# Group attention of a decoder kernel: batches overlapped as a pipeline, and both row tiles of a batch in one instruction

## The edit

Each engine's list for this stage is put in another order. TensorE projects batches 0 and 1 first, and in iteration b it builds the context of batch b, does the tail, the output projection of batch b - 1 and the transpose of q, then the early projections, then the projection of batch b + 2, and last the masked context product and the result's transpose of batch b. VectorE and ScalarE follow in the same order. The instructions that took one tile each take both tiles of a batch, over two neighbouring PSUM banks or both tiles in SBUF: the maximum, the subtraction, the exponential, the move of v, the sum, the reciprocal, the division, and the three steps of the output.

```diff
@@ -194,8 +194,8 @@
         elif layer == "L3a":
             for b in range(B):
                 put(layer, b, ("qT", b))
-                put(layer, b, ("ot", b, 0))
-                put(layer, b, ("wo", b))
+                put(layer, b + 0.5, ("ot", b, 0))
+                put(layer, b + 1, ("wo", b))
                 put(layer, b + 2, ("tail", b))
     order, bank_of, behind = {}, {}, {}
     n, last = 0, [-1, -1]
@@ -317,6 +317,7 @@
         mhalf = sb("mhalf", [P, 2])
         rsum = sb("rsum", [P, 2, 32])
         rrec = sb("rrec", [P, 32])
+        peaks3 = sb("peaks3", [P, T, 32])[:, :, :]
         peak = sb("peak", [P, 2, 2])
         total = sb("total", [P, 4, 2])
         share = sb("share", [P, 4, 2])
@@ -444,6 +445,8 @@
 
         def rel_bias(r, kt):
             return qz[:, 2048 * (r % 2) + 1024 * kt:2048 * (r % 2) + 1024 * kt + 1024]
+
+        both_qkv = score_banks[0].rearrange("p (t c) -> p t c", t=T)
 
         def h_state(b):
             return qz[:, 1536 + 256 * (b % 2):1792 + 256 * (b % 2)]
@@ -1260,19 +1263,18 @@
                 elif layer == "L3a":
                     for b in range(-1, B + 2):
                         if b + 1 < B:
-                            for t in range(T):
-                                n = T * (b + 1) + t
-                                qk3, va3 = qk3s[:, (b + 1) % 2], va3s[:, (b + 1) % 2]
-                                act.wait_ge(s_sub, n + 1)
-                                a_.activation(qk3[:, t, :], qk3[:, t, :], ACT.Exp).then_inc(s_ex3, 1)
-                                if b >= 1:
-
-                                    act.wait_ge(s_ctx3, b)
-                                copy(va3[:, t, 0:128], psS[t][:, 256:384]).then_inc(s_v3, 1)
+                            qk3, va3 = qk3s[:, (b + 1) % 2], va3s[:, (b + 1) % 2]
+                            act.wait_ge(s_sub, b + 2)
+                            a_.activation(qk3, qk3, ACT.Exp).then_inc(s_ex3, 1)
+                            if b >= 1:
+
+                                act.wait_ge(s_ctx3, b)
+                            copy(va3[:, :, 0:128], both_qkv[:, :, 256:384]).then_inc(s_v3, 1)
+                        moves(layer, b)
                         if 0 <= b < B:
                             for i in range(3):
                                 keep_early("L3x", 3 * b + i)
-                        moves(layer, b)
+                        moves(layer, b + 0.5)
 
 
         @block.tensor
@@ -1395,7 +1397,7 @@
                     for t in range(T):
                         ins = across(m[:, P * t:P * t + P], h_state(b)[:, P * t:P * t + P])
                 elif kind == "qT":
-                    pe.wait_ge(s_sm3, 2 * b + 2)
+                    pe.wait_ge(s_sm3, b + 1)
                     for t in range(T):
                         ins = across(m[:, P * t:P * t + P], qk3s[:, b % 2, t, 0:128])
                 elif kind == "gate":
@@ -1870,27 +1872,31 @@
                         fills(layer, s)
                 elif layer == "L3a":
                     def project(b):
+                        if b:
+
+                            pe.wait_ge(s_v3, b)
                         for t in range(T):
-                            if b:
-                                pe.wait_ge(s_v3, T * (b - 1) + t + 1)
                             mm(psS[t][:, 0:384], xT(layer)[:, S * b + P * t:S * b + P * t + P], w(layer, "wqkv"),
                                start=True, stop=False)
                             row_bias(psS[t][:, 0:384], "L3a_bqkv", 0, 384).then_inc(s_qkv, 1)
 
                     project(0)
+                    project(1)
                     for b in range(B + 2):
-                        if b + 1 < B:
-                            project(b + 1)
                         if b < B:
-                            for i in range(3):
-                                project_early("L3x", 3 * b + i)
-                            pe.wait_ge(s_sm3, T * (b + 1))
-                            pe.wait_ge(s_v3, T * (b + 1))
+                            pe.wait_ge(s_sm3, b + 1)
+                            pe.wait_ge(s_v3, b + 1)
                             for t in range(T):
                                 ins = mm(psT[0][:, 0:129], qk3s[:, b % 2, t, 128:256], va3s[:, b % 2, t, 0:129],
                                          start=t == 0, stop=t == 1)
                             ins.then_inc(s_ctx3, 1)
                         fills(layer, b)
+                        if b < B:
+                            for i in range(3):
+                                project_early("L3x", 3 * b + i)
+                        if b + 2 < B:
+                            project(b + 2)
+                        fills(layer, b + 0.5)
 
 
         @block.vector
@@ -2573,51 +2579,55 @@
                     link(v.memset(va3s[:, :, :, 128:130], 1.0))
                     groups = lambda z: z.rearrange("p (g e) -> p g e", e=8)
 
-                    def softmax_groups(b):
-
-                        qk3 = qk3s[:, b % 2]
-                        for t in range(T):
-                            n = T * b + t
-                            dve.wait_ge(s_qkv, n + 1)
-                            if b >= 2:
-
-                                dve.wait_ge(s_ctx3, b - 1)
-                                dve.wait_ge(s_side_full, order[(layer, ("qT", b - 2))] + 1)
-                            link(v.tensor_reduce(rrec[:, :], groups(psS[t][:, 0:256]), AX.X, ALU.max))
-                            tt(groups(qk3[:, t, :]), groups(psS[t][:, 0:256]),
-                               rrec[:, :].unsqueeze(2).broadcast_to([P, 32, 8]), ALU.subtract).then_inc(s_sub, 1)
-                            dve.wait_ge(s_ex3, n + 1)
-                            link(v.tensor_reduce(rrec[:, :], groups(qk3[:, t, :]), AX.X, ALU.add))
-                            link(v.reciprocal(rsum[:, 0, :], rrec[:, :]))
-                            tt(groups(qk3[:, t, :]), groups(qk3[:, t, :]),
-                               rsum[:, 0, :].unsqueeze(2).broadcast_to([P, 32, 8]), ALU.mult).then_inc(s_sm3, 1)
-
-                    def outputs(b):
+                    def subtract_peaks(b):
+                        dve.wait_ge(s_qkv, T * (b + 1))
+                        if b >= 2:
+
+                            dve.wait_ge(s_ctx3, b - 1)
+                            dve.wait_ge(s_side_full, order[(layer, ("qT", b - 2))] + 1)
+                        scores = both_qkv[:, :, 0:256].rearrange("p t (g e) -> p t g e", e=8)
+                        link(v.tensor_reduce(peaks3, scores, AX.X, ALU.max))
+                        tt(qk3s[:, b % 2].rearrange("p t (g e) -> p t g e", e=8), scores,
+                           peaks3.unsqueeze(3).broadcast_to([P, T, 32, 8]), ALU.subtract).then_inc(s_sub, 1)
+
+                    def divide_by_sums(b):
+                        both = qk3s[:, b % 2].rearrange("p t (g e) -> p t g e", e=8)
+                        dve.wait_ge(s_ex3, b + 1)
+                        link(v.tensor_reduce(peaks3, both, AX.X, ALU.add))
+                        link(v.reciprocal(rsum[:, :, :], peaks3))
+                        tt(both, both, rsum[:, :, :].unsqueeze(3).broadcast_to([P, T, 32, 8]), ALU.mult).then_inc(s_sm3, 1)
+
+                    def mask_context(b):
 
                         dve.wait_ge(s_ctx3, b + 1)
                         ctx_ps = psT[0]
                         tt(groups(cm3[:, 0:128]), groups(ctx_ps[:, 0:128]), hmask[:, :].unsqueeze(2).broadcast_to([P, 16, 8]),
                            ALU.mult)
                         ts(cm3[:, 128:144], hmask[:, :], ctx_ps[:, 128:129], None, ALU.mult).then_inc(s_cm3, 1)
+
+                    def outputs(b):
                         dve.wait_ge(s_num3, b + 1)
-                        for t in range(T):
-                            o = psT[1][:, 144 * t:144 * t + 144]
-                            link(v.reciprocal(rrec[:, 0:16], o[:, 128:144]))
-                            link(tt(groups(ol3[:, t, :]), groups(o[:, 0:128]),
-                                    rrec[:, 0:16].unsqueeze(2).broadcast_to([P, 16, 8]), ALU.mult))
-                            ins = tt(ol3[:, t, :], ol3[:, t, :], qk3s[:, b % 2, t, 0:128], ALU.add)
-                        ins.then_inc(s_ol3, 1)
+                        o = psT[1][:, 0:288].rearrange("p (t c) -> p t c", t=T)
+                        rec = rrec[:, 0:32].rearrange("p (t h) -> p t h", t=T)
+                        link(v.reciprocal(rec, o[:, :, 128:144]))
+                        link(tt(ol3.rearrange("p t (h d) -> p t h d", d=8), o[:, :, 0:128].rearrange("p t (h d) -> p t h d", d=8),
+                                rec.unsqueeze(3).broadcast_to([P, T, 16, 8]), ALU.mult))
+                        tt(ol3, ol3, qk3s[:, b % 2, :, 0:128], ALU.add).then_inc(s_ol3, 1)
 
                     for b in range(-1, B + 1):
                         if b + 1 < B:
-                            softmax_groups(b + 1)
+                            subtract_peaks(b + 1)
```

(10 more changed lines are left out.)

## The computation

```python
def _L3_attn_ref(x, Wq, bq, Wk, bk, Wv, bv, Wp, bp):
    N_HEAD = 16
    B, T, C = x.shape
    H = N_HEAD
    d = C // H

    def proj_heads(W, b):
        h = x @ W.T + b
        return h.reshape(B, T, H, d).transpose(0, 2, 1, 3)
    q = proj_heads(Wq, bq)
    k = proj_heads(Wk, bk)
    v = proj_heads(Wv, bv)
    q = jax.nn.softmax(q, axis=-1)
    k = jax.nn.softmax(k, axis=-1)
    k_sum = k.sum(axis=-2, keepdims=True)
    D_inv = 1.0 / (q * k_sum).sum(axis=-1, keepdims=True)
    context = jnp.einsum('bhnd,bhnv->bhdv', k, v)
    out = jnp.einsum('bhqd,bhdv->bhqv', q, context)
    out = out * D_inv + q
    out = out.transpose(0, 2, 1, 3).reshape(B, T, C)
    return out @ Wp.T + bp

x = x + _L3_attn_ref(_layernorm(x, axis=-1), ...)
x = x + _L3_xattn_ref(_layernorm(x, axis=-1), ctx_768, ...)
```

## The kernel as it stood

| | before |
|---|---|
| median of 3 runs | 2515.43 us |
| the profiled execution's own time | 2515.02 us |
| its span | 2513.1 us |
| TensorE busy | 2152.1 us (86%) |
| VectorE busy | 1499.8 us (60%) |
| ScalarE busy | 1193.3 us (47%) |
| GpSimd busy | 839.9 us (33%) |

### Profiler output for the unedited kernel

How to read it: one execution, slowest core, us unless ns; L and a number is a source line. 1 busy time by engine, 2 the same in 40 slices (tenths; PEclk the granted TensorE clock), 3 DMA queues, 4 the chain that set the end, 5 groups by cost and what they waited for, 6 DMA issues and landing times. The chain is left out here.

```text
span 2513.1 us, 49175 instructions
## 1 busy us (share of the span) xinstructions
PE 2152.1 (86%) x16557; PEld 1628.5 (65%) x16557; DVE 1499.8 (60%) x4113; ACT 1193.3 (47%) x3534; POOL 839.9 (33%) x1531
## 2 busy tenths in 40 slices
PE   5999799996897797998997999799966999992597
PEld 4666577774676575887775666588844677762364
DVE  3777456565436565675565777588855566555423
ACT  2777456562234563222675788322222666550132
POOL 2334555332661342233111666100000443330254
PEclk9999899998899898998897999799977999995698
DMA  5000000001120001001000000000000020000012
GB/s 185 2 1 2 1 3 5 4 5 70 42 63 15 1 1 57 1 1 31 2 3 2 2 2 1 1 1 1 1 1 1 1 95 17 3 5 2 16 40 79
DMA packets 28310, 48.25 MB, mean 19 GB/s; under 512 B 4785, under 2 KB 21633, under 8 KB 26817
## 3 DMA queue, kind: packets, MB, share of 16 engines
q1 hardware_dynamic: 22948, 34.63, 4.1%
q0 software_dynamic: 5120, 10.50, 1.4%
HBM read 36.72 MB, written 8.42 MB: 18 GB/s over the span
## 5 line engine op out<-in xcount | busy, mean ns | idle before, releaser
L800 POOL TENSOR_SCALAR prob<-prob,share 128x256 f32<-128x256 f32 x640 | 294.2, 478 | 442.9 <-DVE share L2322 442.9
L1032 ACT ACTIVATE prob<-psS,peak 128x256 f32<-128x256 f32 x640 | 294.2, 472 | 226.6 <-DVE peak L2303 226.6
L2303 DVE TENSOR_REDUCE peak<-psS 128x2 f32<-128x512 f32 x320 | 206.2, 686 | 183.7 <-PE psS L1442 183.5
L1285 PE MATMUL psT<-ident,prob 128*128 128x128 f32 x2048 | 292.6, 285 | 0.3 <-ACT probT L929 0.3
L1285 PEld LDWEIGHTS psT<-ident,prob 128*128 128x128 f32 x2048 | 227.9, 144 | 90.9 <-issue 79.5
L694 POOL TENSOR_TENSOR rstd<-ve,mhalf 128x2 f32<-128x2 f32 x104 | 72.9, 701 | 600.6 <-DVE ve L1929 600.5
L929 ACT ACTIVATE probT<-psT 128x512 f32<-128x512 f32 x240 | 145.2, 605 | 10.3 <-PE psT L1285 7.7
L1442 PE MATMUL psS<-qz 64*128 64x256 f32 x896 | 127.0, 402 | 5.8 <-ACT prob L1032 5.8
L1032 ACT ACTIVATION_READ_ACCUMULATOR prob<-psS,peak 128x1 f32 x640 | 129.7, 203 | 0.0
L2322 DVE RECIPROCAL share<-total 128x2 f32<-128x2 f32 x320 | 52.2, 163 | 116.8 <-ACT prob L1032 116.7
L2329 DVE COPY probT<-psT 128x512 f32<-128x512 f32 x160 | 110.0, 688 | 2.0 <-PE psT L1285 1.7
(11 more groups left out here) (564 smaller groups left out, 5477.4 us busy)
## 6 DMA issues: line engine op xcount, KB each, us to landing
wA<-in_L0f_up SPq DMA_DIRECT2D x1, 2048.0 KB, 16.5
wA<-in_L0f_down SPq DMA_DIRECT2D x1, 2048.0 KB, 21.0
wA<-in_L0f_b SPq DMA_DIRECT2D x1, 2048.0 KB, 7.5
wA<-in_L3f_gate SPq DMA_DIRECT2D x1, 2048.0 KB, 9.1
wA<-in_L3f_up SPq DMA_DIRECT2D x1, 2048.0 KB, 13.6
wA<-in_L3f_down SPq DMA_DIRECT2D x1, 2048.0 KB, 18.1
wB<-in_L1f_w SPq DMA_DIRECT2D x3, 512.0 KB, 8.9
wA<-in_L2f_gate SPq DMA_DIRECT2D x1, 1152.0 KB, 5.5
```

Of the source, the lines that this page charges most:

```text
L800: ins = g_.tensor_scalar(z, z, share[:, 2 * (g % 2) + i, t:t + 1], 1.0, ALU.mult, ALU.mult)
L1032: ins = a_.activation(prob[:, 2 * (g % 2) + i, 256 * t:256 * t + 256], psS[i][:, 256 * t:256 * t + 256], ACT.Exp, bias=peak[:, i, t:t + 1] ...
L1285: return nc.tensor.transpose(out_, in_, ident[:, :])
L2303: v.tensor_reduce(peak[:, i, :], psS[i][:, :].rearrange("p (t k) -> p t k", t=T), AX.X, ALU.max, negate=True).then_inc(s_pair_max, 1)
```

## Measured

The kernel now needs 1.4% less time.

The changed kernel takes 2479.98 us (median of four runs, 2470.18 to 2485.64) against 2514.57 us before: a ratio of 0.9858, with a 95% interval of 0.9838 to 0.9879. That is about 35 us less, clearly faster and just outside the range on its fast side.

What follows compares the result with a forecast made beforehand. A chain of dependent steps per batch was taken to bound the fourth block's group attention; 21 us from the shorter period, plus 2 us at the first batch, less 1 us at the last, gave 2492 us, 8 times in 10 between 2481 and 2505.

Steps and rivals of the forecast that it cites:

- The mechanism: Fourth block's group attention: a dependent chain of 13.29 us a batch bounds it, no engine full; other batches' work fills the holes.
- the size of TensorE's work in a batch: Group attention of the fourth block: TensorE's work, 9.2 us a batch before, was estimated at 8 to 9 us after.
- a period of 10.3 us: Group attention, per batch: TensorE's work plus its wait gives about 10.3 us, so 7 x 3.0 = 21 us saved.
- the clock rise: TensorE in the group attention: fewer pauses lift the granted clock from 0.80, within the estimate of 8 to 9 us.
- TensorE's wait for the outputs: Each batch of the group attention: TensorE still waits for VectorE's fused output step, about 1.2 us.
- its strongest way to slower: ScalarE's output-projection move behind the next batch's fused exponential serialises waits: 14 us a batch, kernel about 2520 us; slower: 0.03.
- The start: First batch of the group attention: no longer behind early projections, it may give 2 us more.
- the end: Last batch of the group attention: its output step behind three early projections gives about 1 us back.
- Fusing: VectorE's softmax and outputs: half the instructions, so its 7.0 us a batch falls by about 1 us.

## Afterwards

### Why the prediction was right in its direction and too small

**The main cause: the engines' lists, reordered together, wait less for each other in turn.** The stage, which is the last block's group attention, went from 121.7 to 88.4 us, 33.3 of the some 35 us gained. With the new order alone and one instruction per tile it takes 93.6 us, with the fused instructions alone in the old order 110.5 us. In the middle, between the first and the last mask step, VectorE's idle time fell from 43.7 to 19.7 us. TensorE's waits fell there from 27.9 to 15.6 us, and its busy time by another 18.5 us, as its granted clock stayed at 1.00 where it had been 0.80. The order works only as a whole: with VectorE's list alone put back, the stage takes 118.0 us, and with VectorE's list alone made new, 128.1 us.

**The mechanism was right.** The prediction said that a chain of dependent steps bounds each batch, that no engine is full, and that other batches' work goes into the holes. VectorE's waits for projection, context, exponential and inverse deviation, 28.8 us in the middle before, are 0.8 us after.

**The step that failed is the size of TensorE's work in a batch.** The prediction took 9.2 us before, estimated 8 to 9 us after, added a wait of 1.2 us, and got a period of 10.3 us. That is a little above its own sum of 9.2 to 10.2 us; the sum's middle, 9.7 us, would have given some 25 us in place of 21. Measured are 46.60/7 = 6.7 us of work and 15.6/7 = 2.2 us of waits, 8.9 us in all. The prediction had the clock rise, but by far too little: the granted clock went from 0.80 to 1.00, and every matmul of the middle ran at 2.4 GHz. The same 24 projections took 486 to 954 ns each before and 484 to 488 after, and the matmuls of the whole stage 82.29 us before and 63.87 us after. The Trainium skill, page "Perfetto Trace Analysis", section "Identifying the Most-Contended Engine", warns that TensorE's matmul busy time is not a good measure of how near it is to its limit. The reason given there is that matmuls are pipelined; these runs bear out the warning for another reason, the clock.

**A higher clock in the old order did not pay.** With 14 idle-filling transposes a batch in the kernel before, the clock of the middle rose from 0.80 to 0.90, and the kernel took 2514.05 us, a ratio of 1.0009 (0.9989 to 1.0028). Of some 10 us that TensorE's own matmuls became shorter, about half went into longer waits for ScalarE (7.0 us before, 12.3 us then) and a small part into the transposes themselves. What a clock of 1.00 would be worth in the old order was not reached, and how much of the 33.3 us the clock is worth in the new order was not measured by itself; both stay open.

**A wait was left out, in the other direction.** The prediction counted only TensorE's wait for the outputs (1.2 us; measured 1.37). There is a second one, 1.20 us in five batches: the transpose of q needs a bank that ScalarE empties only after the next batch's fused exponential. ScalarE's moves behind that exponential are what the prediction named as its strongest way to slower, with a period of 14 us. They cost TensorE 1.2 us and VectorE 1.1 us a batch (6.7 us in six waits for the residual), and the period came to 8.9 us.

**The ends.** The start was to give 2 us and gave 4.4 (14.68 to 10.26), the end was to give back 1 us and gave back 1.7 (14.02 to 15.73). With 30.6 us of the middle in place of 21, these make 33.3 us in place of 22. (22 us off the 2515.4 us before is 2493; the forecast was 2492.)

**Fusing was rightly the smaller term.** Taking both tiles of a batch in one instruction took VectorE's busy time in the middle from 49.3 to 42.7 us, 0.94 us a batch against about 1 us predicted, and gave 5.3 us on top of the order.

### What to carry to other kernels

When engines work through batches in turn, write down for each engine what it does between sending a batch off and needing the reply, and change their lists together: here VectorE's list alone, or TensorE's and ScalarE's without it, was slower than no reordering at all with the same instructions (128.1 and 118.0 us against 110.5). Take the busy time of TensorE at a granted clock below 1.00 as an upper bound of its work, and look at how short the same instructions are where the clock is full. Do not expect a higher clock to pay by itself while another engine's answer ends the waits: here 0.90 in place of 0.80 left the time as it was.

### What the runs showed that I had not expected

- Half a reorder can cost more than it saves: 128.1 and 118.0 us against 110.5 us with no reorder, all with the same fused instructions. In both runs the clock fell back to 0.78, against 0.88.
- An unchanged stage differed between the two profiled executions, and its granted clock with it. These are windows of the third block's attention, over the same exponentials from the first to the last, before and after:

```profile
1188.00:1342.00 154.00, 153.57 (x2662) 108.68 (x2658) 85.85 (x199) 110.97 (x352) 19.05 (x39) 0.91 0.01 3
```

```profile
1189.00:1335.20 146.20, 145.19 (x2651) 103.23 (x2650) 85.87 (x200) 110.89 (x352) 19.05 (x39) 0.97 0.01 3
```

  At 0.91 against 0.97 it took 7.8 us more, with VectorE and ScalarE equally busy. So the spans of this pair of traces overstate the change by some 10 us (44.7 against the medians' 34.6), and the length of the stage is the better measure here (33.3).
